# Gate and up over all row tiles, then down over all of them with its sums in PSUM; weights turned while packed

**Profile.** How to read it: one execution, slowest core, us unless ns; L and a number is a source line. 1 busy time by engine, 2 the same in 40 slices (tenths; PEclk the granted TensorE clock), 3 DMA queues, 4 the chain that set the end, 5 groups by cost and what they waited for, 6 DMA issues and landing times.

```text
span 1609.6 us, 19139 instructions
## 1 busy us (share of the span) xinstructions
PE 1449.9 (90%) x7094; PEld 737.3 (46%) x7094; DVE 1274.8 (79%) x1568; ACT 464.9 (29%) x750; POOL 740.9 (46%) x409
## 2 busy tenths in 40 slices
PE   8877768359999999999999969999999999999999
PEld 7776656124444444444444424444444444444443
DVE  5987657568898888898897867898898888879854
ACT  4554534022232232232222222222322222223210
POOL 2577555545444363454453424453544544545420
PEclk9988879779999999999999979999999999999999
DMA  5666956986657656666575699775575565755623
GB/s 141 177 181 151 186 142 185 240 189 114 111 103 125 111 108 124 105 117 111 100 135 95 167 202 251 168 131 104 99 134 105 108 116 105 125 111 103 110 46 118
DMA packets 558316, 215.50 MB, mean 134 GB/s; under 512 B 499216, under 2 KB 543120, under 8 KB 557712
## 3 DMA queue, kind: packets, MB, share of 16 engines
q10 hardware_dynamic: 463360, 117.20, 43.0%
q1 hardware_dynamic: 94864, 97.09, 21.6%
HBM read 73.21 MB, written 24.12 MB: 60 GB/s over the span
## 4 chain that ended last, share of the span: by engine, by line
PE 73%; DVE 7%; ACTq 4%; issue 4%; POOL 4%; DMA 4%; ACT 3%; SPq 1%; DVEq 0%; POOLq 0%
PE bank L820 14%; PE bank L821 14%; PE bank L822 14%; PE bank L847 4%; PE bank L863 4%; PE bank L848 4%; PE bank L849 4%; PE bank L865 4%; PE bank L864 4%; ACTq L627 2%; POOL mix L485 2%; DMA x_half<-mix 2%; PE bank L798 1%; ACTq L577 1%; ACT att L545 1%
## 5 line engine op out<-in xcount | busy, mean ns | idle before, releaser
L474 POOL TENSOR_TENSOR att<-att 128x1024 f16<-128x1024 f32 (+1 forms) x127 | 356.5, 2820 | 214.7 <-ACT att L614 214.7
L1185 DVE SCALAR_TENSOR_TENSOR acc<-bank,y_scale,acc 128x512 f32<-128x512 f32 x352 | 261.6, 745 | 155.7 <-PE bank L865 136.9
L485 POOL TENSOR_TENSOR mix<-tmp,mix 128x512 f16<-128x512 f32 x84 | 113.7, 1353 | 469.9 <-ACT mix L677 469.9
L820 PE MATMUL bank<-xT,att 128*128 128x512 f16 x592 | 225.7, 381 | 36.8 <-ACT tmp L647 36.7
L820 PE MATMUL bank<-xT,w_even 128*128 128x512 f16 x616 | 235.0, 382 | 25.0 <-DVE tmp L1162 15.6
L821 PE MATMUL bank<-xT,w_even 128*128 128x512 f16 x616 | 235.0, 381 | 0.0
L822 PE MATMUL bank<-xT,w_even 128*128 128x512 f16 x616 | 234.9, 381 | 0.0
L614 ACT ACTIVATE att<-att 128x1024 f16<-128x1024 f32 (+1 forms) x127 | 151.4, 1195 | 261.6 <-DVE att L1078 148.8
L821 PE MATMUL bank<-xT,att 128*128 128x512 f16 x592 | 225.6, 381 | 0.0
L822 PE MATMUL bank<-xT,att 128*128 128x512 f16 x592 | 225.4, 381 | 0.0
L1078 DVE TENSOR_TENSOR att<-att,s_sb 128x1024 f32<-128x1024 int32 x84 | 152.7, 1818 | 1.5
(11 more groups left out here) (117 smaller groups left out, 2108.0 us busy)
## 6 DMA issues: line engine op xcount, KB each, us to landing
raw<-in_L_ffn_w_dram SPq DMA_DIRECT2D x172, 128.0 KB, 4.6
bias_w<-in_L_ffn_w_dram SPq DMA_DIRECT2D x42, 256.0 KB, 3.2
acc<-in_x_dram SPq DMA_DIRECT2D x16, 512.0 KB, 6.2
att<-in_ctx_dram SPq DMA_DIRECT2D x16, 512.0 KB, 6.5
x_res<-acc SPq DMA_DIRECT2D x16, 512.0 KB, 5.6
acc<-x_res SPq DMA_DIRECT2D x16, 512.0 KB, 5.0
out_dram<-acc SPq DMA_DIRECT2D x16, 512.0 KB, 3.3
xT<-x_half SPq DMA_DIRECT2D x7, 1024.0 KB, 9.3
```

The lines of the kernel that those rows point to most:

```text
L474: nc.gpsimd.tensor_tensor(v[:, :, 1, :], wf(n)[:, first:first + count, :], v[:, :, 0, :], ALU.subtract).then_inc(s_wlo[part], 1)
L820: nc.tensor.matmul(dst, w_hi, x_hi, start=first, stop=False, skip_group_check=more)
L1185: nc.vector.scalar_tensor_tensor(out=a, in0=y, scalar=y_scale[:, 0:1], in1=a, op0=ALU.mult, op1=ALU.add).then_inc(s_acc, 1)
```

**Old kernel.**

- time, median of 3: 1610.27 us (1607.97 to 1610.71)
- profiled execution: 1611.74 us, span 1609.6 us
- PE busy: 1449.9 us, 90%
- VectorE busy: 1274.8 us, 79%
- GpSimd busy: 740.9 us, 46%
- ScalarE busy: 464.9 us, 29%
- DMA: 215.5 MB

**Task.**

```python
# x, ctx: (16, 128, 1024) fp32
x = x + cross_attention(layernorm(x), ctx, ctx)     # 8 heads; Wq, Wk, Wv, Wo are 128x128
n = layernorm(x)
W1, W3 = dequant(w1, s1), dequant(w3, s3)           # 2752 x 1024
W2     = dequant(w2, s2)                            # 1024 x 2752
x = x + (silu(n @ W1.T) * (n @ W3.T)) @ W2.T

def dequant(w, s):          # Q4_0: a byte (kept in an int32) holds two signed 4-bit values
    msb, lsb = w >> 4, (w & 15 ^ 8) - 8
    g = concatenate([msb, lsb], axis=1).reshape(-1, 64)   # groups of 64 share a scale
    return (g * s[:, None]).reshape(out_features, in_features)
```

**Change tried.** The feed-forward part is put in two passes for each half of the batches. First all 22 tiles of gate and up, with `h` of all of them kept in SBUF (`hbuf`, 42 blocks of high and low fp16 and one for the short last tile). Then 44 items of down: 22 tiles for each half of the output columns, all 8 PSUM banks as sums, 8 units of 3 matmuls in an item; `add_y` runs 8 times after items 21 and 43. `a_ps`, `b_ps` and `c_ps` have two banks each in the first pass, and products 3 and 4 of a tile run in the step after it.

The weights are packed to four 4-bit values in an int32 (bias of 8), opened as int16, turned by DMA as int16, and scaled after that; the scales, turned once on TensorE and kept in DRAM, are broadcast from there for each matrix of each tile (`load_sc`). The two fp16 parts of a tile are then written straight to where TensorE reads them.

Beside the attention only 4 of the 8 pairs of batches are normalised, split and turned. The other 4 are loaded back from `x_res` beside the first half's down pass. `x_half` is gone, and the transposes are issued by SyncE instead of ScalarE.

```diff
-    RING = 6
+    RING = 8
-        w13_even = sb("w13_even", [P, 7 * L], fp16)
-        raw13 = sb("raw13", [P, 2, K * G], i32)
-        acc = sb("acc", [P, BH, L], fp32)
+        hbuf = sb("hbuf", [P, END * 2 * L + L], fp16)
+        w13 = sb("w13", [P, 13, 2, HALF], fp16)
+        wf = sb("wf", [P, 7, HALF], fp32)
+        raw13 = sb("raw13", [P, K * G], i32)
+        nat13 = sb("nat13", [P, L], i16)
+        turned13 = sb("turned13", [P, 2, K, P], i16)
+        sc13 = sb("sc13", [P, K, P], fp32)
...
+            def turn_w(n, m):                                  # SyncE
+                sp.wait_ge(s_unp[m], n + 1 if m == 0 else whole(n))
+                after(sp, s_w[m], n if m == 0 else whole(n) - 1)
+                sp.dma_start(turned13[:, m], nat13[:, :], transpose=True).then_inc(w_turned[m], 16)
...
+            def load_sc(n, m):                                 # ScalarE's queue
+                i = n % NT
+                if m == 1:
+                    act.wait_ge(s_w[0], n + 1)
+                elif n > 0 and is_end(n - 1):
+                    act.wait_ge(s_w[0], n)
+                elif n > 0:
+                    act.wait_ge(s_w[1], whole(n - 1))
+                rows = sT_end if is_end(n) else sT[m][i * 2 * K:(i + 1) * 2 * K]
+                rows = rows.rearrange("(c e) h -> e c h", e=2)
+                for e in range(2):
+                    act.dma_start(sc13[e * G:(e + 1) * G], rows[e:e + 1].to_broadcast([G, K, P])).then_inc(sc_in[m], 16)
...
             def step(n):                                       # TensorE
-                for s, form in enumerate((p1, p6, p2, p5, p7, p3, p4)):
-                    form(n)
-                    units(n, s, 2 if s == SLOTS - 1 else 1)
+                p1(n)
+                p6(n)
+                if not first(n):
+                    p3(n - 1)
+                    p4(n - 1)
+                p7(n)
+                p2(n)
+                p5(n)
...
+            def down(q):
+                i, d, half = q % NT, q // NT % 2, q // ITEMS
+                w = w2T[q % 2]
+                pe.wait_ge(s_lo["2"], q + 1)
...
+                for u in range(UNITS):
+                    dst, tok = o_ps[u][:, :], cols(u)
...
+                        h = hi_lo(i)
+                        nc.tensor.matmul(dst, h[:, 0, tok], w[:, 0, :], start=i == 0, stop=False)
+                        nc.tensor.matmul(dst, h[:, 0, tok], w[:, 1, :], start=False, stop=False)
+                        mm = nc.tensor.matmul(dst, h[:, 1, tok], w[:, 0, :], start=False, stop=False)
...
+            def unpack(n, m):                                  # VectorE
...
+                nc.vector.tensor_scalar(even, even, 0xFFFF, FLIP, ALU.bitwise_and, ALU.bitwise_xor).then_inc(s_pack[m], 1)
+                dve.wait_ge(s_pack[m], done + 1)
+                nc.vector.scalar_tensor_tensor(out=even, in0=odd, scalar=16, in1=even, op0=ALU.logical_shift_left,
+                                               op1=ALU.bitwise_xor).then_inc(s_pack[m], 1)
+                dve.wait_ge(s_pack[m], done + 2)
+                nc.vector.tensor_scalar(dst[:, :, 0, :], even, 4, MASK, ALU.logical_shift_right, ALU.bitwise_and)
+                nc.vector.tensor_scalar(dst[:, :, 1, :], even, MASK, None, ALU.bitwise_and).then_inc(s_unp[m], 1)
...
+            def scale(n, m):
+                dve.wait_ge(w_turned[m], 16 * (n + 1 if m == 0 else whole(n)))
+                dve.wait_ge(sc_in[m], 32 * (n + 1 if m == 0 else whole(n)))
...
+                nc.vector.scalar_tensor_tensor(out=w, in0=turned13[:, m].rearrange("p c h -> p (c h)"), scalar=-8.0,
+                                               in1=sc13[:, :, :].rearrange("p c h -> p (c h)"), op0=ALU.add, op1=ALU.mult).then_inc(s_w[m], 1)
...
+            def step(n):                                       # VectorE; first and last steps cut
+                    add_t3(n - 1)
+                    add_c22(n - 1)
+                    scale(n + 1, 1)
+                    combine_w(n + 1)
+                    unpack(n + 2, 0)
+                    add_c12(n - 1)
+                    make_h(n - 1, 1)
+                    add_c21(n - 1)
+                    make_h(n - 1, 0)
+                    add_t2(n)
+                    unpack(n + 2, 1)
+                    h_low_0(n - 1)
+                    scale(n + 2, 0)
```

More of the change, by code:

```diff
@@ L150, in w13_at, with kb @@
[L150 to L155, removed]
+        early = hbuf[:, :].bitcast(fp32)
+        def kb(first, count):
+            return early[:, int(first * KB):int((first + count) * KB)]
+        proj_nat = kb(0, 2)
+        top_row = kb(2, 1.5)
+        wT = kb(4, 2).rearrange("p (n o) -> p n o", n=4)
@@ new lines, in w_place, with w_block, w_part, wf_part @@
+        def w_place(n, part):
+            half, i = n // NT, n % NT
+            return W_PLACES[part][(i + 1 + half) % 2]
+        def w_block(n, j):
+            for part, (j0, count) in W_PARTS.items():
+                if j0 <= j < j0 + count:
+                    return w13[:, w_place(n, part) + j - j0]
+        def w_part(n, part):
+            place, count = w_place(n, part), W_PARTS[part][1]
+            return w13[:, place:place + count]
+        def wf_part(part):
+            j0, count = W_PARTS[part]
+            return wf[:, j0:j0 + count, :]
@@ L197, in bass_xattn_ffn_kernel @@
         s_hlo = [sem("s_hlo0"), sem("s_hlo1")]
[L198 to L201, removed]
+        s_item, s_y, s_acc = sem("s_item"), sem("s_y"), sem("s_acc")
+        acc_in = [sem(f"acc_in{u}") for u in range(UNITS)]
+        out_done = [sem(f"out{u}") for u in range(UNITS)]
         def after(eng, s, count):
@@ L215, in ends, with batch_of, used, item_done @@
             return (n + 1) // NT
[L217 to L226, removed]
+        def batch_of(half, u):
+            return half * BH + 2 * (u % NP) + u // NP
+        def used(part, n):
+            return whole(n) if part == "z" else n + 1
+        def item_done(eng, q):
+            if q >= 0:
+                if q % NT == END:
+                    eng.wait_ge(s_y, UNITS * (q // NT + 1))
+                else:
+                    eng.wait_ge(s_item, whole(q))
+        NORM_AT = {2: 0, 5: 1, 8: 2, 11: 3}
+        w13_rows = [w.rearrange("(h c) j -> h c j", c=K) for w in (w1, w3)]
+        w2_rows = w2.rearrange("(d p m r) j -> d p m r j", p=P, m=2, r=ROWG)
         block = stack.enter_context(nc.Block())
@@ new lines, in load_pair @@
+            def load_pair(p):
+                sp.wait_ge(res_out[0], 16 * (p + 1))
+                sp.wait_ge(res_out[1], 16 * (p + 1))
+                after(sp, s_xlo["c"], p)
+                if p == NP:
+                    for part in ("x", "y0", "y1"):
+                        sp.wait_ge(s_lo[part], NT)
+                for odd in range(2):
+                    dst = xc[:, 2 * odd:2 * odd + 2, :].rearrange("p j l -> p (j l)")
+                    sp.dma_start(dst, x_res[2 * p + odd]).then_inc(pair_in, 16)
@@ new lines, in turn_x @@
+            def turn_x(p, part):
+                j, count = X_PARTS[part]
+                sp.wait_ge(s_xlo[part], p + 1)
+                if p == NP:
+                    sp.wait_ge(s_end[1], 1)
+                if p == PAIRS - 1:
+                    for u in (3, 4):
+                        sp.wait_ge(out_done[u], 16)
+                dst = xT[:, p % NP, 2 * HH * j:2 * HH * (j + count), :]
+                sp.dma_start(dst, x16[:, j:j + count].rearrange("p j h l -> p (j h l)"), transpose=True).then_inc(x_turned[part], 16)
@@ new lines, in turn_w2, with load_acc @@
+            def turn_w2(q):
+                sp.wait_ge(s_unp[2], q + 1)
+                after(sp, s_w[2], q - 1)
+                sp.dma_start(turned2[:, q % 2].rearrange("p (r c) -> p r c", c=P), nat2[:, :], transpose=True).then_inc(w_turned[2], 16)
+            def load_acc(half, d, u):
+                b = batch_of(half, u)
+                n = half * NT + END
+                if d == 1 and u in (3, 4):
+                    sp.wait_ge(s_lo["z"], whole(NT))
+                elif d == 1:
+                    sp.wait_ge(out_done[u], 16 * (2 * half + 1))
+                elif u == 0:
+                    sp.wait_ge(s_h[1], n + 1)
+                elif u < 3:
+                    sp.wait_ge(s_hlo[u - 1], n + 1)
+                else:
+                    sp.wait_ge(s_end[0 if u in (5, 6) else 1], half + 1)
+                sp.wait_ge(res_out[b % 2], 16 * (b // 2 + 1))
+                sp.dma_start(piece(d, u), x_res[b][:, d * HALF:(d + 1) * HALF]).then_inc(acc_in[u], 16)
@@ L410, in _ @@
+            for u in range(UNITS):
+                sp.wait_ge(out_done[u], 64)
         @block.gpsimd
@@ L524, in _ @@
-            combine_x(B // 2 - 1)
-            x_low_odd(B // 2 - 1)
-            for n in range(NS):
-                ffn_step(n)
+                if b in NORM_AT:
+                    rstd_2(2 * NORM_AT[b])
+                    rstd_2(2 * NORM_AT[b] + 1)
+                if b - 1 in NORM_AT:
```

(243 more changed lines are left out.)

1293 lines of the change are left out of this document (589 added, 704 removed).

**Effect.** New time over old: 1.112, so slower.

The changed kernel takes 1788.94 us (median, 1786.57 to 1797.69) against 1610.08 us before: ratio 1.112, 95% interval 1.109 to 1.116. It is 179 us slower. The profiled execution has a span of 1795.8 us.

What follows compares the result with a forecast made beforehand. The prediction took TensorE to set the end in the feed-forward steps. From 1610 us it took 126 us of gains, giving 1484, then added 42 for scales and 20 for x's second half and turns: 1545 us, range 1475 to 1610.

Steps and rivals of the forecast that it cites:

- TensorE's work as unchanged: Feed-forward part: the number of matmuls stays, 0.212 us each; a gate-and-up step takes 17.8 us, an item of down 5.1.
- steady steps 85 us earlier: Attention: half of x's making and the parking in DRAM leave it, so the steady steps begin 85 us earlier.
- TensorE's waits at the change of halves: Feed-forward part: this wait of 15.6 us goes, and those for `h`'s low part, about 25 us over both halves.
- The step that failed first: Gate and up: waiting for w3's scales in single `sc13` costs 1 us a step, 42 us; VectorE's work is about 15 us.
- The step that failed second: Down passes: x's second half beside down and the turns between passes cost another 20 us.
- The strongest way to a slower kernel: Gate and up: the loop of transfer and VectorE's work lasts 22 us, adding 176 us to 1484, 1660; chance of slower 0.10.

**Why the prediction was wrong.**

The main cause: the change takes VectorE's load down, but puts its work into loops that must close in a shorter time. Before, a step with 28 us of TensorE's work held gate, up and down together. Now a gate-and-up step has 18.06 us of it and a down item 5.2 us, and the loops of single buffers, transfers and held operations take 22.5 us and, in the second down pass, about 6.2 us an item. That is 4.4 us in each of 42 steps, about 185 us, and 99 and 48 us in the two down passes (323 and 272 us against 1040 x 0.215 = 224). Together they are some 330 us. The kernel before lost some 70 us after its steady steps had begun (1271 us, in which its trace has 5596 matmuls, 1203 us at 0.215). From that point to the end the changed kernel takes 1527.6 us against 1271.0, 257 us more; its steps begin 70 us earlier, which leaves 186, the difference of the two spans, 1795.8 and 1609.6 us. Three edits that open the loops took 136 us off.

Point by point:

- The prediction took TensorE's work as unchanged, 0.212 us for a matmul, 17.8 us for a gate-and-up step and 5.1 us for an item. That held where TensorE was not kept waiting: 0.215 us. Behind some waits the matmuls came every 0.43 us instead, at half the granted clock, which the prediction had no term for. And these are the times that TensorE needs, not those that the steps take.
- It forecast steady steps 85 us earlier, as half of x's making and the parking in DRAM leave the attention. Right in direction and nearly in size: from 338.6 to 268.2 us, 70 us.
- It forecast that TensorE's waits at the change of halves (15.6 us) and for `h`'s low part (12.9 us in the stretch read) go. They did go. New waits of 103 us for w2's low part took their place, which the prediction had no term for.
- The step that failed first: the prediction put 1 us a step, 42 us in all, on the single buffer of scales, because VectorE would keep about 15 us of work in a step of 17.8. The steps took 4.4 us more than TensorE's work, about 185 us in all. In the changed kernel VectorE goes on 5.7 us after the end of the scaling of w1 (410.17 + 1.22), when w3's scales have landed (417.09); the 6.2 us that the prediction had for a load of that size was close. What it left out is that almost all of VectorE's other work lies in the same round: 16.8 us from the scaling of w3 to the end of that of w1. Both together are the 22.5 us. With a second buffer for w3's scales alone the steps fell by 2.26 us, from 22.5 to 20.2, and the kernel from 1789 to 1722 us.
- The same step counted VectorE's operations at their plain lengths. One packing operation takes 0.29 us alone and 3.10 us beside a 3.10 us operation of GpSimd, and VectorE was busy for 16.6 us of a step, not 15. With that operation of GpSimd, and ScalarE's part of the same blocks, moved ahead, so that it runs beside additions from PSUM, the kernel with the second buffer fell by another 46 us, from 1722 to 1676 us. The Trainium skill (SBUF — State Buffer, "SBUF: two separate sides") says that VectorE and GpSimd share a port pair that one operation holds for its whole length, where VectorE's has two SBUF inputs or runs in a two-port mode. The trace agrees: the held operation ended 0.15 us after GpSimd's. It has one SBUF input, and in which mode it ran the traces don't show.
- The step that failed second: 20 us for x's second half and the turns between the passes, with items of down at TensorE's 5.1 us. (The prediction's terms add up to 1546 us, not 1545.) Leaving x's second half out took 21 us off in one run, near the term, but with the other loop of the pass still in place. The second down pass, which has nothing of x beside it, is also 48 us too long. Packing, the issue of a transpose (1.2 us of SyncE's queue), two loads behind it and their landing follow each other in every item. A second buffer for w2's raw weights, on top of the two edits before, brought that pass from 272 to 248 us, and the kernel from 1676 to 1653 us.
- The strongest way to a slower kernel that the prediction gave was a loop of 22 us in gate and up, at 1660 us and a chance of 0.10. The loop was 22.5 us, so it had named the right mechanism and thought it unlikely. That the length fits so well is in part luck: no rows were given for the 22 us, and held operations, which it did not count, are in the 22.5. The 1660 us were too few, as the down passes had no like term.

The three repairs together take 136 us off (1789 to 1653) and leave the kernel 2.9% behind the old one. About 100 us of what TensorE still loses after the start of the steps, some 183 us, lie in the first down pass, which stays at 323 us. What holds it is only partly settled. Leaving x's second half out shortened the pass by 20 us in the kernel without the repairs. In the trace with the three repairs a transpose of x held SyncE's queue for 6.71 us and w2's transpose came behind it; and VectorE waits 19.1 us in this pass for raw weights of the next half's first gate-and-up tiles, as it does not in the second. Neither was taken away there.

**What to carry to other kernels.**

When a step is cut into shorter ones, write down every loop through a single buffer again: landing of the transfer, plus all that the in-order engine does before it frees the buffer, against the consumer's time for the shorter step. A share of busy time (VectorE at 63% here) says nothing of such a loop. Put long GpSimd operations beside VectorE's work from PSUM; that took 46 us of 1722 off here. Try an order on one queue with the landing times in hand: with two loads issued ahead of the transpose, and packing ahead of scaling, the transpose landed later and the kernel took 49 us more.

**What the runs showed of the hardware.**

An operation of VectorE on SBUF alone can be held while an operation of GpSimd runs. A packing operation of 128x256 int32 took 3.10 us instead of 0.29 and ended 0.15 us after GpSimd's; a scaling of two SBUF operands took 2.95 us instead of 1.22. Additions with an operand in PSUM kept 0.68 us beside the same GpSimd operation.

A transpose of 128x512 16-bit values was 2.5 us from its issue to the engine that waits for it, and 4.2 us with two loads of 192 KB in all issued just ahead of it on the same queue. A transpose of x held its issuing queue for 6.71 us.

TensorE's matmuls came every 0.43 us instead of 0.215, at a granted clock of 0.51, in most of the 4.8 us after it had stood for 6.75 us; not every wait was followed by this.
